# First layer of a graph network: bias and carried sums added by DVE, turns of five engines ordered anew

**Profile.** How to read it: one execution, slowest core, us unless ns; L and a number is a source line. 1 busy time by engine, 2 the same in 40 slices (tenths; PEclk the granted TensorE clock), 3 DMA queues, 4 the chain that set the end, 5 groups by cost and what they waited for, 6 DMA issues and landing times. The chain is left out here.

```text
span 7177.0 us, 92771 instructions
## 1 busy us (share of the span) xinstructions
PE 3964.5 (55%) x19082; PEld 2849.3 (40%) x19082; DVE 4821.9 (67%) x15331; ACT 3396.4 (47%) x8205; POOL 4062.3 (57%) x3636
## 2 busy tenths in 40 slices
PE   4877898898867776665535344266894502410000
PEld 1344566666644554444323232156793401410000
DVE  5788566656655665665656566488548687876997
ACT  0022366666666775554555444377441363245333
POOL 3773455655646776776777777300463174466454
PEclk8999999999978888666555555588995555555555
DMA  4200122222224444443557666599893563454332
GB/s 169 75 0 0 48 74 81 80 74 81 75 74 143 164 164 136 122 123 104 166 143 164 151 183 186 197 336 334 302 328 111 175 212 112 142 179 145 100 97 75
DMA packets 445416, 1008.66 MB, mean 141 GB/s; under 512 B 108780, under 2 KB 113775, under 8 KB 445228
## 3 DMA queue, kind: packets, MB, share of 16 engines
q1 hardware_dynamic: 337420, 854.84, 34.1%
q0 software_dynamic: 107808, 151.92, 10.3%
HBM read 519.90 MB, written 493.63 MB: 141 GB/s over the span
## 5 line engine op out<-in xcount | busy, mean ns | idle before, releaser
L525 POOL DMA_INDIRECT xrow<-T,gidx x588 | 618.3, 1052 | 711.9 <-POOLq L548 508.2
L525 POOL DMA_INDIRECT r_X<-E,gidxb x392 | 431.0, 1100 | 152.0 <-issue 111.3
L985 PE MATMUL psX<-mask,X 128*128 128x512 f32 x784 | 418.0, 660 | 131.9 <-ACT eT L1055 118.4
L1414 PE MATMUL r_psO<-bias_L_gnn_b_l,ones 1*128 1x512 f32 x400 | 275.6, 774 | 328.4 <-ACT r_xT L1443 328.4
L488 ACT ACTIVATE sd<-var,epsc 128x4 f32<-128x4 f32 (+2 forms) x500 | 150.1, 300 | 629.2 <-DVE var L506 447.7
L1673 PE MATMUL r_psO<-bias_L_gnn_b_l,ones 1*128 1x512 f32 x200 | 205.5, 1128 | 436.6 <-ACT r_z L1711 436.6
L998 PEld LDWEIGHTS psM<-wrel,eT 128*128 128x128 f32 x3136 | 405.2, 203 | 89.2 <-issue 89.2
L525 POOL DMA_INDIRECT X<-in_x_dram,srcidx x196 | 217.0, 1107 | 369.8 <-PE psX L985 304.5
L1140 DVE SCALAR_TENSOR_TENSOR acc<-acc,same,psM 128x128 f32<-128x128 f32 x196 | 68.0, 347 | 521.7 <-PE psM L998 517.9
L998 PE MATMUL psM<-wrel,eT 128*128 128x128 f32 x3136 | 404.3, 285 | 0.0
L2345 POOL DMA_INDIRECT out_dram<-r_s_res,outidx x200 | 209.1, 1046 | 267.5 <-ACT r_s_res L493 221.1
(11 more groups left out here) (415 smaller groups left out, 14772.4 us busy)
## 6 DMA issues: line engine op xcount, KB each, us to landing
T<-r_lin_out SPq DMA_DIRECT2D x100, 544.0 KB, 7.0
r_s_own<-T SPq DMA_DIRECT2D x150, 272.0 KB, 2.9
AS<-r_acc SPq DMA_DIRECT2D x147, 256.0 KB, 4.3
T<-n_tout SPq DMA_DIRECT2D x50, 544.0 KB
r_lin_nodes<-T SPq DMA_DIRECT2D x50, 544.0 KB, 6.1
T<-r_s_tout SPq DMA_DIRECT2D x100, 272.0 KB, 2.1
r_fin_nodes<-T SPq DMA_DIRECT2D x50, 544.0 KB, 3.8
GS<-r_s_acc SPq DMA_DIRECT2D x98, 264.0 KB, 2.1
```

The costliest lines, as they stand in the source:

```text
L525: pool.indirect_dma_start(out=dst, out_offset=None, in_=table, in_offset=bass.IndirectOffsetOnAxis(ap=index, axis=0), bounds_check=last, o ...
L985: m = t.matmul(psX[:, half * 512:(half + 1) * 512], X[:, s.par * TS + k, :], mask[:, k % 2, half * 512:(half + 1) * 512], start=True, stop ...
L1414: t.matmul(ps[:, :, :], ones[0:1, :], biases[f"L1_gnn_b_l{k_}"][0:1, :, :], start=True, stop=False)
```

**Starting point.**

| what | before |
| --- | --- |
| median of three runs | 7181.43 us |
| the profiled execution's own time | 7178.77 us |
| its span | 7177.0 us |
| TensorE matmuls busy | 3964.5 us (55%) |
| VectorE (DVE) busy | 4821.9 us (67%) |
| ScalarE (ACT) busy | 3396.4 us (47%) |
| GpSimd (POOL) busy | 4062.3 us (57%) |
| self products of the first layer (L1013), first and last start | 797.3 and 2107.6 us |

**Reference program.**

```python
def layer0(h, src, dst, edge_type, W_self, b_self, W_rel, gamma, beta):
    out = h @ W_self.T + b_self
    for rid in range(8):
        w = (edge_type == rid).astype(h.dtype)
        msgs = h[src] * w[:, None] @ W_rel[rid].T
        agg = segment_sum(msgs, dst, num_segments=50000)
        deg = segment_sum(w, dst, num_segments=50000)
        out = out + agg / maximum(deg, 1.0)[:, None]
    x = relu(out)
    return (x - mean(x)) * rsqrt(var(x) + 1e-5) * gamma + beta

x = layernorm(x + layer0(x, ...))      # three further layers follow
```

**Patch.** The bias and the sums no longer go through TensorE: the self products start psO alone, DVE adds the bias, spread over the partitions, as it takes psO to y (`add_bias`), adds acc to the targets' group of y (`add_messages`), and ScalarE's relu works on y in place. The list of turns is written anew on all five engines, some turns moved by one step. The chain of semaphores behind gamma's product is replaced by a semaphore of its own (`scaled`). Cut to its core:

```diff
-    "L3_gnn_b2", "L3_gnn_gamma", "L3_gnn_beta")}
-biases = {k: sb("bias_" + k, [1, TS, D]) for k in ("L0_gnn_b_self", "L1_gnn_b_l0", "L1_gnn_b_l1")}
+    "L3_gnn_b2", "L3_gnn_gamma", "L3_gnn_beta", "L0_gnn_b_self")}
+biases = {k: sb("bias_" + k, [1, TS, D]) for k in ("L1_gnn_b_l0", "L1_gnn_b_l1")}
...
-    pipelined(sp, [(keep, 1), (load, 2), (store, -3)], ends=3)
+    pipelined(sp, [(load, 1), (keep, 1), (store, -3)], ends=3)
...
-    unrolled(pool, [(fetch, 3), (residual, 0), (fetch_own, 2), (lead_sums, 2), (place_records, 0)], ends=3)
+    unrolled(pool, [(residual, -1), (fetch_own, 1), (lead_sums, 1), (place_records, 2), (fetch, 3)], ends=3)
...
         u = s.n * 3 + q
         ps = psO[(s.par + q) % 2]
         pe.wait_ge(s_ev, u + 1)
-        wait(pe, s_y, u - 1)
-        t.matmul(ps[:, :], ones[0:1, :], biases["L0_gnn_b_self"][0:1, :, :], start=True, stop=False)
-        if q == 2:
-            pe.wait_ge(s_sum, s.n * TS + TS)
+        wait(pe, s_bias, u - 1)
         for j in range(TS):
-            if q == 2:
-                t.matmul(ps[:, j * P:(j + 1) * P], ident[:, :], acc[:, s.par * TS + j, :], start=False, stop=False)
-            m = t.matmul(ps[:, j * P:(j + 1) * P], xT[:, q, j * P:(j + 1) * P], wself[:, :], start=False, stop=j == TS - 1)
+            m = t.matmul(ps[:, j * P:(j + 1) * P], xT[:, q, j * P:(j + 1) * P], wself[:, :], start=True, stop=True)
         m.then_inc(s_out, 1)
     def transposes(s, q):
...
-    pipelined(pe, [(edges(0), 2), (turns(0), 1), (edges(1), 2), (messages(0), 2), (products(0), 1), (turns(1), 1),
-                   (edges(2), 2), (messages(1), 2), (products(1), 1), (turns(2), 1), (edges(3), 2), (messages(2), 2),
-                   (products(2), 1), (messages(3), 2)], ends=3)
+    pipelined(pe, [(products(1), 0), (edges(0), 2), (messages(2), 1), (products(2), 0), (edges(1), 2), (turns(1), 1), (messages(3), 1),
+                   (messages(0), 2), (edges(2), 2), (products(0), 1), (turns(2), 1), (messages(1), 2), (edges(3), 2), (turns(0), 2)], ends=3)
...
     def relu(q):
         def part(s):
             g = GROUPS[q]
-            act.wait_ge(s_out, s.n * 3 + q + 1)
-            if q == 0:
-                wait(act, s_app1, free(s, 1))
-            sc.activation(y[s.par][:, g * TS:(g + 1) * TS, :], psO[(s.par + q) % 2][:, :], ACT.Relu).then_inc(s_y, 1)
+            if q == 2:
+                act.wait_ge(s_full, s.n + 1)
+            else:
+                act.wait_ge(s_bias, s.n * 3 + q + 1)
+            ys = y[s.par][:, g * TS:(g + 1) * TS, :]
+            sc.activation(ys, ys, ACT.Relu).then_inc(s_y, 1)
         return part
     def first_std(s):
...
-    pipelined(act, [(evacuate_edge(0), 2), (evacuate(0), 1), (second_norm(0), -2), (evacuate_edge(1), 2), (first_std, 0), (relu(0), 1), (evacuate(1), 1),
-                    (second_norm(1), -2), (evacuate_edge(2), 2), (relu(1), 1), (evacuate(2), 1), (first_norm(0), 0), (evacuate_edge(3), 2), (relu(2), 1),
-                    (first_norm(1), 0), (second_std, -1)], ends=3)
+    pipelined(act, [(first_norm(1), -1), (evacuate_edge(2), 2), (evacuate(1), 1), (second_std, -2), (relu(2), 0), (evacuate_edge(3), 2),
+                    (evacuate(2), 1), (relu(0), 1), (second_norm(0), -2), (relu(1), 1), (evacuate_edge(0), 3), (second_norm(1), -2), (first_std, 0),
+                    (evacuate_edge(1), 3), (evacuate(0), 2), (first_norm(0), 0)], ends=3)
...
-                wait(dve, s_out, free(s, 3))
+                wait(dve, s_full, s.n - 1)
...
+    def add_bias(q):
+        def part(s):
+            g = GROUPS[q]
+            ys = y[s.par][:, g * TS:(g + 1) * TS, :]
+            dve.wait_ge(s_out, s.n * 3 + q + 1)
+            if q == 0:
+                wait(dve, s_app1, free(s, 1))
+            v.tensor_tensor(ys, psO[(s.par + q) % 2][:, :].rearrange("p (j f) -> p j f", j=TS), spread(rows["L0_gnn_b_self"], TS), ALU.add).then_inc(s_bias, 1)
+        return part
+
+    def add_messages(s):
+        ys = y[s.par][:, 0:TS, :]
+        dve.wait_ge(s_bias, s.n * 3 + 3)
+        dve.wait_ge(s_sum, s.n * TS + TS)
+        v.tensor_tensor(ys, ys, acc[:, s.par * TS:(s.par + 1) * TS, :], ALU.add).then_inc(s_full, 1)
+
...
         stats(ch1, 0, y[s.par], s_var1)
     def scale(s):
-        ch2.begin(s)
         zs = z[s.par][:, :, :]
         dve.wait_ge(s_app1, s.n + 1)
-        ch2.mark(v.tensor_tensor(zs, zs, spread(rows["L0_gnn_gamma"], U), ALU.mult))
+        v.tensor_tensor(zs, zs, spread(rows["L0_gnn_gamma"], U), ALU.mult).then_inc(s_scaled, 1)
     def add_rest(s):
         zs = z[s.par][:, :, :]
         dve.wait_ge(s_rest, s.n + 1)
-        dve.wait_ge(s_ch2, ch2.base + 1)
+        dve.wait_ge(s_scaled, s.n + 1)
         v.tensor_tensor(zs, zs, rest[s.par][:, :, :], ALU.add).then_inc(s_added, 1)
     def second_stats(s):
+        ch2.begin(s)
         dve.wait_ge(s_added, s.n + 1)
         stats(ch2, 1, z[s.par], s_var2)
-    pipelined(dve, [(factors(ch2b, 1, s_std2, s_norm2, s_res), -2), (first_stats, 0), (scan(0), 2), (masks(2), 2), (factors(ch1b, 0, s_std1, s_norm1, s_app1), 0),
-                    (scan(1), 2), (masks(3), 2), (scale, -1), (scan(2), 2), (masks(0), 3), (add_rest, -1), (second_stats, -1), (scan(3), 2), (masks(1), 3)], ends=3)
+    pipelined(dve, [(masks(2), 2), (scan(3), 1), (second_stats, -2), (masks(3), 2), (add_bias(0), 1), (scan(0), 2), (masks(0), 3),
+                    (factors(ch2b, 1, s_std2, s_norm2, s_res), -2), (scale, -1), (scan(1), 2), (add_bias(1), 1), (add_rest, -1), (masks(1), 3),
+                    (first_stats, 0), (add_bias(2), 1), (scan(2), 2), (factors(ch1b, 0, s_std1, s_norm1, s_app1), 0), (add_messages, 1)], ends=3)
     edges_gathered()
     slots_moved()
     closing([*loaded, *stored, *kept, *rest_], c)
```

More of the change, by code:

```diff
@@ L883, in gnn_kernel @@
                           "transposed", "evacuated", "product_ready", "relu_done", "chain1", "chain1b", "chain2", "chain2b", "residual_ready",
-                          "var1", "std1", "norm1", "applied1", "added", "var2", "std2", "norm2", "result_ready", "carry_ready", "cleared", "rows_recorded")
+                          "var1", "std1", "norm1", "applied1", "added", "var2", "std2", "norm2", "result_ready", "carry_ready", "cleared", "rows_recorded",
+                          "biased", "messages_added", "scaled")
             (s_iota, s_mask, s_etr, s_eev, s_msg, s_sum, s_tr, s_ev, s_out, s_y, s_ch1, s_ch1b, s_ch2, s_ch2b, s_rest, s_var1, s_std1, s_norm1, s_app1,
-             s_added, s_var2, s_std2, s_norm2, s_res, s_carry, s_set, s_rows) = rest_
+             s_added, s_var2, s_std2, s_norm2, s_res, s_carry, s_set, s_rows, s_bias, s_full, s_scaled) = rest_
             GROUPS = (1, 2, 0)
@@ L1113, in _ @@
                     dve.wait_ge(s_iota, 1)
-                    ch1, ch1b, ch2, ch2b = Chain(dve, s_ch1, U + 4), Chain(dve, s_ch1b, 1), Chain(dve, s_ch2, U + 5), Chain(dve, s_ch2b, 1)
+                    ch1, ch1b, ch2, ch2b = Chain(dve, s_ch1, U + 4), Chain(dve, s_ch1b, 1), Chain(dve, s_ch2, U + 4), Chain(dve, s_ch2b, 1)
                     def masks(k):
@@ L2504, in gnn_kernel @@
                 closing([*loaded, *x3_loaded, *kept, *stored, *rest_], c)
-PREP_LOADS = 16 * (6 + 2 + 2 + 2 + 4 + 2 + 3 * 3 + 9 + 3 * TS)
+PREP_LOADS = 16 * (6 + 2 + 2 + 2 + 4 + 2 + 3 * 3 + 10 + 2 * TS)
 _INS = ["x", "src", "dst", "edge_type_8", "edge_weight",
```

**Estimate beforehand.** TensorE sets the pace before, GpSimd's 20 us floor after; four engines between 17 and 20 us without full overlap give 21.8 us per step. 48 x 5.5 us is 262 us off: 6920 us, range 6845 to 7020.

**Outcome.** The kernel now needs 3.3% less time.

The kernel after takes 6945.23 us, the median of four runs (6938.38 to 6955.5), against 7184.24 us before: a ratio of 0.9666, 95% interval 0.9651 to 0.968, 239 us off. Forecast were 6920 us, 6845 to 7020, so time and direction held. The sum that led there held only in part.

A forecast was written before the change was run, and what follows sets the result against it.

The forecast's parts named there:

- TensorE sets the pace, about 19 us of work without bias, carry, gap and slow start: First layer's repeated step of 27.27 us: TensorE sets the pace; without its gap and slow start it would need about 19 us.
- 4.0 us of removed products per step alone would give 6990 us: First layer, TensorE: if only 4.0 us per step came off, the kernel would take 6990 us.
- The new order closes most of the gap at eT: First layer: shifting whole turns by a step should close most of TensorE's 2.70 us wait for ScalarE's copy of eT.
- GpSimd becomes the floor: First layer's step: GpSimd, 16.4 us busy plus 0.30 us of issue before each of twelve indirect transfers, sets the floor, 20 us.
- That floor is 20 us, and 1.8 us on top are lost overlap: First layer's step: GpSimd's floor is 20 us; full overlap is not likely, so 21.8 us was taken.
- 5.5 us off a step, 48 times: First layer: 48 steps each lose 5.5 us, 262 us off in all, giving about 6920 us.
- DVE at 19 to 19.5 us: First layer's step: four additions of about 0.6 us each, 2.4 us on 16.5 us, bring DVE to 19 to 19.5 us.
- ScalarE near 17 us, and nothing changes after the layer: First layer's step: ScalarE stays near 17 us; nothing after the layer changes.
- It ends slower if DVE's additions hold TensorE back and it runs slow: First layer: DVE's additions hold PSUM back, TensorE idles and runs slow; 29 us per step, 7265 us; chance of slower 0.07.

**Why the time was right and half of the sum was not.**

Main cause. The new order of turns won most of the time. Before, TensorE stood still once per step for some 2.6 us (57.2 us in 22 steps) and then ran at a lower clock for a while: in the step of these rows its gap was 2.70 us, and the four mask products behind it took 3.65 us instead of 1.88, with a granted clock of 0.51 from 1511.0 to 1514.3 us.

```profile
PE psX L985 <- ACT eT L1055: 57.2, 22, 3.6
```

```profile
1504.97 3.45 POOL L951 TENSOR_TENSOR rest<-own,row_L_gnn_beta 128x1536 f32<-128x1536 f32 x1
...
1506.56 1.90 DVE L1147 TENSOR_TENSOR ln<-st 128x12 f32<-128x12 f32 x1
...
1509.08 0.30 ACT L488 ACTIVATE sd<-var,epsc 128x12 f32<-128x12 f32 x1 [2.04 <-DVE var L1151]
...
1509.40 0.81 DVE L1122 TENSOR_SCALAR mask<-place,relplace,coef 128x1024 f32<-128x1024 f32 x1
...
1509.59 1.01 ACT L1055 COPY eT<-psX 128x1024 f32<-128x1024 f32 x1 [0.21 <-issue]
```

The reason lay in two lists: ScalarE's second square root (sd) stood ahead of its copy of eT and waited for DVE's variance, and DVE built the next mask behind those same statistics. The rows show one thing more: the small operation ln, 0.18 us elsewhere, took 1.90 us and ended with GpSimd's sum for rest (own plus beta), at 1508.4 us, so some 1.7 us of the chain in front of the square root were this stall. No run takes the stall alone away.

The new order with the old arithmetic took 6994.46 us against 7186.03 (ratio 0.9737), some 190 of the 239 us; the old kernel with only those two turns moved took 7042.16 us (0.9787), and TensorE's clock in the layer rose from 0.94 to 1.00 in both. Per step the new order took off 4.3 us (26.97 to 22.64 on average): the wait of 2.6 us, and 1.8 us by which the same products ran shorter at the full clock (24.4 to 22.6 us busy). Taking the bias and carry products off TensorE and adding on DVE brought the remaining 50 us, and only in the new order.

Point by point:

- *TensorE sets the pace, about 19 us of work without bias, carry, gap and slow start.* Right: TensorE's matmuls are busy for 18.9 us per step after the change, at full clock.
- *4.0 us of removed products per step alone would give 6990 us.* Wrong, and the step that failed: it took removed work of the pacing engine for removed time. In the new order the products were worth 3.7 us of TensorE's work per step (22.6 to 18.9 us), but the step fell by 0.7 us only, as GpSimd then set the pace. With the arithmetic alone in the old order the kernel took 7167.35 us, 19 us off, because the wait for eT grew from 2.6 to 4.8 us per step and more of TensorE's work ran at the lower clock (0.89 granted in the same stretch, against 0.94 before). With the two turns moved as well it took 7109.22 us, against 7042.16 with the two turns and the old arithmetic: there it costs time.
- *The new order closes most of the gap at eT.* Right in direction, but taken as the smaller part. That wait fell from 57.2 to 8.4 us in 600 us. On its own the order brings the step from 27.27 to 22.64 us, where TensorE is busy throughout.
- *GpSimd becomes the floor.* Right: after the change it waits for no other engine, and 599.5 of 600 us are its work and its own gaps. With gamma's product left out, its busy time and the step both fell by 0.6 us. With its records placed after the layer the step fell by 1.5 us, but there a stall of DVE shrank too.
- *That floor is 20 us, and 1.8 us on top are lost overlap.* Wrong in size: the floor itself is 21.9 us, and GpSimd's overlap is complete. Its busy time is 17.7 us per step instead of 16.4, as the transfers grew: 1.02 to 1.23 us on average for records, 1.03 to 1.20 for the rows of own. Its gaps are 4.2 us instead of 3.6, as the first gather of own stands 0.77 us behind the sum for rest. The 1.8 us for lost overlap had no row behind them; that the forecast's 21.8 us met the 21.94 us of the trace was luck.
- *5.5 us off a step, 48 times.* The row of 27.27 us was a long step; on average a step went from 26.97 to 21.89 us, 5.1 us off. That is most of the difference between the 262 us forecast and the 239 us measured.
- *DVE at 19 to 19.5 us.* Too low: it is busy 20.6 us per step (562.8 x 21.94/600), of which some 4 us are one small operation (var, usually 0.17 us) that stands still beside GpSimd's sum for rest. Before, that stall was 1.8 us per step. The mask that TensorE waits 1.77 us for now stands in DVE's list right behind it. The additions were near their price, 0.69 us from PSUM and 0.68 us from SBUF against 0.6.
- *ScalarE near 17 us, and nothing changes after the layer.* Right: 16.7 us (457.15 x 21.94/600), and the layer alone is 242 us shorter.
- *It ends slower if DVE's additions hold TensorE back and it runs slow.* That did not come about as a whole, but it is what the additions do in the old lists: a gap of 4.65 us, then mask products of 3.75 us.

Why GpSimd's transfers grew: three of twelve per step now begin while DVE works on two inputs in SBUF. The kernel after, around gamma's product:

```profile
1304.93 1.75 DVE L1183 TENSOR_TENSOR z<-z,row_L_gnn_gamma 128x1536 f32<-128x1536 f32 x1
...
1305.86 1.70 POOL L525 DMA_INDIRECT own<-in_x_dram,ownidx  x1 [0.30 <-issue]
...
1315.13 1.55 POOL L525 DMA_INDIRECT X<-in_x_dram,srcidx  x1 [0.30 <-issue]
```

The transfer at 1305.86 us, begun inside gamma's product, took 1.70 us instead of 1.0; one beside the sum with rest took 1.78 us, the one at 1315.13 beside the new sum with acc 1.55 us. Between 1000 and 1600 us 83 transfers begin inside one of these three operations, and all of them end 0.86 to 0.92 us after it, about a transfer's own length; the 192 that meet none of the three take at most 1.03 us. On average the three are 0.7, 0.9 and 0.55 us longer, some 2 us per step, where before the change one transfer of X per step was longer, by 0.36 us. With gamma's product left out the kernel took 6919.57 us, about 27 us less, a third of the 84 us (48 x 1.75) that the product itself lasted. Here DVE's time counts by what it does to GpSimd.

The Trainium skill, in "SBUF — State Buffer", section "Who interferes with whom", says that a DVE instruction with two inputs in SBUF contends with a GpSimd instruction that reads SBUF; in section "SBUF: two separate sides" it says that the one that starts first keeps the shared ports for its whole length and the other stands still. The trace of the kernel before agrees: ln, two inputs in SBUF, began 1.59 us after the sum for rest, took 1.90 us instead of 0.18 and ended with it. In the kernel after, var took 4.16 us and ended with rest at 1324.1 us, but its record begins before that of rest. Two inputs are not the whole of it for the transfers: without gamma's product, 12 gathers of own that began inside a mask, which reads one tensor, took 1.53 us. What exactly the transfers wait for is not told apart by these runs.

Left open: what holds the step at 20.4 us once GpSimd is relieved, what of the order's remaining 36 us over the two moved turns belongs to which of the other turns, what each of the two is worth alone, and what a place for GpSimd's sum for rest where DVE has no two-input work would win. None of these was tried.

**What to carry to other kernels.**

Before counting removed work of the pacing engine as time, look at what stands just ahead of the instruction that it waits for in the other engines' lists: a small operation that waits there for a long chain may cost more than all that is removed. Work moved to another engine needs the lists ordered for it; the same change of arithmetic was worth 50 us in one order and cost some 75 us (0.0104 of 7184) in another. A small operation that lasts ten times its usual length is a stall: look for what ends with it on the other engine. When a step has been tightened, add up busy time and issue of every engine, the quiet ones too: the one that waits for nobody is the new floor.

**What was not expected of the hardware.**

- The lower of TensorE's two clock levels (1.2 instead of 2.4 GHz) came behind the longer gaps only. Behind gaps of up to 1.8 us four mask products took at most 1.99 us in the kernel after. Behind gaps of 2.4 to 3.6 us, in the kernel before and in that with the arithmetic and the two turns moved, they took anything from 1.95 to 3.78 us; behind 4.65 to 5.35 us, with the arithmetic alone, 3.48 to 3.75.
- Operations of 12 elements per partition can take 4 us: var, 0.17 us, lasted 4.16 us beside a GpSimd sum of 3.45 us, and its record begins 0.68 us before GpSimd's does. The twelve bn_stats, one input each, were not lengthened beside that sum in the kernel before (2.42 us, as elsewhere).
- Indirect transfers of about 1.0 us lasted up to 2.09 us when they began inside a DVE operation of 1.75 us, though the two share no data.
